# A coupled reservoir, attention and FFN on eight cores: one coarse sweep with the coupling in place of two, and other work order around it

### What is the reference?

```python
def cond(q0, p0, drive_seq, coupling, bias):     # 128 RK4 steps, DT = 0.01, 256 states
    def derivative(q, p, drive):
        dq = q - q ** 3 / 3.0 - p + drive + jnp.tanh(q) @ coupling.T + bias
        dp = 0.08 * (q + 0.7 - 0.8 * p)
        return dq, dp
    ...                                          # q and p clipped to +-20 after each step
    return q_trace                               # [8, 128, 256]

x = x + attn(cond(cond_2048, cond_2048, x, L0_cond_coupling, L0_cond_bias), qkv, o_proj, gamma, beta)
x = x + ffn(cond2(x, cond_2048, Wq, Wk, Wv, Wo), w_gate_up, w_down)
# attn: layer norm, one causal head of 256, o_proj, residual; cond2: attention over 256 channels
# with a key mask; ffn: silu(gate) * up, hidden 1024
```

### What was edited?

PASSES goes from 3 to 2: one coarse sweep is left, and it has the products of the coupling with the tanh of the guess. The guess gets a term linear in time for the bias (`ramp`, made by GpSimd). The coupling is loaded first and x_feat second, and the next loads wait for the coupling; the coupling is cast to f16 by VectorE in place of ScalarE, ahead of the guess; the drive `d_16` is made by GpSimd in place of VectorE. GpSimd makes three of the diagonal matrices at first, ScalarE two, and one follows later. The fillers go from 7, 1, 1, 1, 1 to 6, 1, 1. In the residual the order of the products puts all of the first chunk's ahead of what only the second needs. In the turn d_p is computed ahead of d_th, and its product goes first. `sel8` and `sel` move into the tail. The bound SETTLED is raised from 2^-4 to 2^-3.5.

```diff
@@ -62,8 +62,8 @@
 UNIT_F = 2.0 / DT * SHARE
 UNIT_D = 2.0 / DT
 UNIT_E = 2.0 / STEP * UNIT_F
-PASSES = 3
-MID_UNIT = [UNIT_C, 2.0 * UNIT_C, 2.0 * UNIT_C]
+PASSES = 2
+MID_UNIT = [UNIT_C, 2.0 * UNIT_C]
 KEEP_P = math.exp(-EPS_P * BETA * STEP)
 FEED_P = EPS_P * STEP * math.exp(-EPS_P * BETA * STEP / 2)
 P_TIMES = float(np.float16(SHARE * FEED_P / UNIT_C))
@@ -71,13 +71,13 @@
 P_FROM_1 = -P_SHIFT * (1.0 - EPS_P * STEP / 2 * BETA) * SHARE / P_TIMES
 CORNER = math.sqrt(DT / (12.0 * UNIT_C * COARSE))
 
-WARM = [7, 1, 1, 1, 1]
+WARM = [6, 1, 1]
 WARM_TAIL = [0, 1, 1, 1, 1, 1, 1, 3, 1, 1]
 GUESS_DECAY = 0.25
 STAGES = 4
 
 
-SETTLED = 2.0 ** -4
+SETTLED = 2.0 ** -3.5
 TURNED = 2.0 ** -8
 CURVED = 2.0 ** -3.5
 INSIDE = 15.0
...
@@ -425,6 +426,8 @@
             nc.vector.bn_stats(stats[:, :], psum[:, 3, 0:N]).then_inc(s["stats_done"], 1)
             dve.wait_ge(s["stats_done"], 1)
             nc.vector.bn_aggr(mv[:, :], stats[:, :]).then_inc(s["mv_done"], 1)
+            if not again:
+                nc.vector.tensor_reduce(sel8[:, :], ident[:, :].rearrange("p (h t) -> p t h", t=DK), AX_X, ALU.add).then_inc(sel_done, 1)
             dve.wait_ge(s["rstd_done"], 1)
             nc.vector.tensor_scalar(xn[:, :], psum[:, 3, 0:N], mv[:, 0:1], rstd[:, :], ALU.subtract, ALU.mult).then_inc(s["xn_done"], 1)
 
@@ -433,6 +436,10 @@
             nc.vector.tensor_scalar(xnt[:, 0, :], psum[:, 1, 0:P], gam[:, 0:1], bet[:, 0:1], ALU.mult, ALU.add).then_inc(s["xnt_dve"], 1)
             dve.wait_ge(s["km_done"], 1)
             nc.vector.tensor_scalar(km[:, :], km[:, :], NEG, None, ALU.mult).then_inc(s["km_done"], 1)
+            if not again:
+                dve.wait_ge(sel_done, 1)
+                nc.vector.tensor_copy(sel[:, :].rearrange("p (n r) -> p n r", n=TILES)[:, :, 0:DK],
+                                      sel8[:, None, :].to_broadcast([P, TILES, DK])).then_inc(sel_done, 1)
             dve.wait_ge(s["z_psum"], 1)
             nc.vector.tensor_copy(z[:, 0, :], psum[:, 2, 0:T]).then_inc(s["z_dve"], 1)
             dve.wait_ge(s["s_psum"], 1)
@@ -494,9 +501,9 @@
 
         @block.sync
         def _(sp):
+            sp.dma_start(ct[:, :, :], coupling_t).then_inc(s["ct_in"], 16)
             sp.dma_start(xf[:, :, :], x_feat).then_inc(s["xf_in"], 16)
-            sp.dma_start(ct[:, :, :], coupling_t).then_inc(s["ct_in"], 16)
-            sp.wait_ge(s["xf_in"], 16)
+            sp.wait_ge(s["ct_in"], 16)
             for dst, src in ((wqt, wq_t), (wkt, wk_t)):
                 sp.dma_start(dst[:, :, :], src).then_inc(s["qk_in"], 16)
             for dst, src in ((wvt, wv_t), (wo_sb, wo)):
@@ -517,34 +524,43 @@
             nc.gpsimd.affine_select(out=ident[:, :], in_=ident[:, :], compare_op=ALU.not_equal, fill=1.0,
                                     base=0, pattern=[[-1, P]], channel_multiplier=1).then_inc(s["consts"], 1)
             pool.wait_ge(s["consts"], 1)
-            for i, times in enumerate(DIAGS):
-                nc.gpsimd.tensor_scalar(diag[:, i, :], ident[:, :], times, 0.0, ALU.mult, ALU.add).then_inc(s["diags"], 1)
+            for i in (EIGHTH, BOX, MINUS_P):
+                nc.gpsimd.tensor_scalar(diag[:, i, :], ident[:, :], DIAGS[i], 0.0, ALU.mult, ALU.add).then_inc(s["diags"], 1)
             nc.gpsimd.memset(cgrow[:, :, :, 0:2], 0.0).then_inc(s["zeroed"], 1)
-            pool.wait_ge(s["cond_done"], 2)
-            nc.gpsimd.tensor_copy(cadd[:, :, :, 0], v0[:, None, :, 0].to_broadcast([P, PASSES - 1, NC])).then_inc(s["starts_done"], 1)
-            nc.gpsimd.tensor_copy(cadd[:, :, :, 1], cond_u[:, None, :].to_broadcast([P, PASSES - 1, NC])).then_inc(s["starts_done"], 1)
             nc.gpsimd.memset(eadd[:, :, 0:2], 0.0).then_inc(s["zeroed"], 1)
             nc.gpsimd.memset(dq[:, :, :], 0.0).then_inc(s["zeroed"], 1)
+            pool.wait_ge(s["rate_done"], 1)
+            pool.wait_ge(s["t_done"], 1)
+            for c in range(NC):
+                nc.gpsimd.tensor_scalar(ramp[:, c, :], mid_t[:, :], bias_u[:, c:c + 1], None, ALU.mult).then_inc(s["ramp_done"], 1)
+            pool.wait_ge(s["rate_done"], 2)
+            pool.wait_ge(s["xf_in"], 16)
+            for c in range(NC):
+                nc.gpsimd.tensor_scalar(d_16[:, c, :], xf[:, c, :], bias_d[:, c:c + 1], None, ALU.add).then_inc(s["d_16_done"], 1)
+            pool.wait_ge(s["cond_done"], 2)
+            nc.gpsimd.tensor_copy(cadd[:, :, 0], v0[:, :, 0]).then_inc(s["starts_done"], 1)
+            nc.gpsimd.tensor_copy(cadd[:, :, 1], cond_u[:, :]).then_inc(s["starts_done"], 1)
             pool.wait_ge(s["cond_done"], 3)
             nc.gpsimd.tensor_copy(q_end[:, :, 0], cond_f[:, :]).then_inc(s["starts_done"], 1)
             for to, times in ((id_four, 4.0), (id_curb, -1.0 / (12.0 * UNIT_F))):
                 nc.gpsimd.tensor_scalar(to[:, :], ident[:, :], times, 0.0, ALU.mult, ALU.add).then_inc(s["id_done"], 1)
-            nc.gpsimd.affine_select(out=causal[:, :], in_=causal[:, :], compare_op=ALU.is_ge, fill=MASKED,
-                                    base=0, pattern=[[-1, T]], channel_multiplier=1).then_inc(s["consts"], 1)
 
             last = PASSES - 1
-            pool.wait_ge(s["cq_done"], last)
-            nc.gpsimd.tensor_tensor(fall[:, :, :], cq[:, last - 1, :, 1:M + 1], cq[:, last - 1, :, 2:M + 2], ALU.subtract).then_inc(s["fall_done"], 1)
+            pool.wait_ge(s["ccub_done"], PASSES)
+            nc.gpsimd.tensor_tensor(fall[:, :, :], cq[:, :, 1:M + 1], cq[:, :, 2:M + 2], ALU.subtract).then_inc(s["fall_done"], 1)
             pool.wait_ge(s["fall_done"], 1)
             pool.wait_ge(s["open_sq_done"], 1)
             nc.gpsimd.tensor_tensor(corner[:, :, :], fall[:, :, :], open_sq[:, :, :], ALU.mult).then_inc(s["corner_done"], 1)
             for c in range(NC):
                 pool.wait_ge(s["q_done"], c + 1)
                 nc.gpsimd.tensor_tensor(less[:, c, :], q_end[:, c, 0:T], q_end[:, c, 1:T + 1], ALU.subtract).then_inc(s["less_done"], 1)
-            pool.wait_ge(s["cth_done"], PASSES - 1)
+            pool.wait_ge(s["cth_done"], PASSES)
             nc.gpsimd.tensor_tensor(th_sq[:, :, :], cth[:, last, :, :], cth[:, last, :, :], ALU.mult).then_inc(s["th_sq_done"], 1)
             pool.wait_ge(s["th_sq_done"], 1)
             nc.gpsimd.tensor_scalar(sech[:, :, :], th_sq[:, :, :], -1.0, 1.0, ALU.mult, ALU.add).then_inc(s["sech_done"], 1)
+            nc.gpsimd.tensor_scalar(diag[:, TURN, :], ident[:, :], DIAGS[TURN], 0.0, ALU.mult, ALU.add).then_inc(s["turn_diag_done"], 1)
+            nc.gpsimd.affine_select(out=causal[:, :], in_=causal[:, :], compare_op=ALU.is_ge, fill=MASKED,
+                                    base=0, pattern=[[-1, T]], channel_multiplier=1).then_inc(s["consts"], 1)
             pool.wait_ge(s["both_sq_done"], NC)
             nc.gpsimd.tensor_scalar(open_at[:, :, :], both_sq[:, :, :], -0.5, 1.0, ALU.mult, ALU.add).then_inc(s["swing_done"], 1)
             pool.wait_ge(s["swing_done"], 1)
@@ -557,6 +573,9 @@
         def _(act):
             act.dma_start(small[:, :], small_in).then_inc(s["cond_in"], 16)
             nc.scalar.preload_act_table_set("exp_and_others")
+            act.wait_ge(s["consts"], 1)
+            for i in (ONE, MINUS_FED):
+                nc.scalar.activation(diag[:, i, :], ident[:, :], ACT.Copy, scale=DIAGS[i]).then_inc(s["late_diags"], 1)
             act.wait_ge(s["cond_in"], 16)
             nc.scalar.activation(decay[:, :], cf[:, :], ACT.Square, scale=GUESS_DECAY ** 0.5).then_inc(s["decay_done"], 1)
             act.wait_ge(s["decay_done"], 1)
@@ -565,7 +584,7 @@
                 nc.scalar.activation(guess[:, c, :], mid_t[:, :], ACT.Exp, scale=decay[:, c:c + 1]).then_inc(s["guess_done"], 1)
 
             def squares(r, mid):
-                act.wait_ge(s["cmid_done"], r + 1)
+                act.wait_ge(s["cmid_done"], NC + r)
                 nc.scalar.activation(csq[:, r, :, :], mid, ACT.Square, scale=(2.0 / 3.0 / MID_UNIT[r] ** 3) ** 0.5).then_inc(s["csq_done"], 1)
 
             def tanhs(r, mid):
@@ -581,20 +600,16 @@
                                      scale=v_rate[:, c:c + 1]).then_inc(s["still_done"], 1)
 
             squares(0, v0[:, :, 1:M + 1])
+            tanhs(0, v0[:, :, 1:M + 1])
             act.wait_ge(s["zeroed"], 3)
             grows(0)
-            act.wait_ge(s["ct_in"], 16)
-            nc.scalar.activation(c_16[:, :, :], ct[:, :, :], ACT.Copy, scale=SHARE).then_inc(s["c_16_done"], 1)
             act.wait_ge(s["np_done"], 1)
-            act.wait_ge(s["rate_done"], 2)
-            still_drive(0)
-            squares(1, cmid[:, 0, :, :])
-            tanhs(1, cmid[:, 0, :, :])
-            grows(1)
-            still_drive(1)
+            act.wait_ge(s["rate_done"], 3)
+            for c in range(NC):
+                still_drive(c)
             last = PASSES - 1
-            squares(last, cmid[:, 1, :, :])
-            tanhs(last, cmid[:, 1, :, :])
+            squares(last, cmid[:, :, :])
+            tanhs(last, cmid[:, :, :])
```

(163 more changed lines are left out.)

### Where does the old version spend its time?

How to read it: one execution, slowest core, us unless ns; L and a number is a source line. 1 busy time by engine, 2 the same in 40 slices (tenths; PEclk the granted TensorE clock), 3 DMA queues, 4 the chain that set the end, 5 groups by cost and what they waited for, 6 DMA issues and landing times.

```text
span 42.2 us, 758 instructions; the slowest of 8 cores (41.8 to 42.3 us)
## 1 busy us (share of the span) xinstructions
PE 34.3 (81%) x238; PEld 23.0 (54%) x238; DVE 21.8 (52%) x94; ACT 20.1 (48%) x60; POOL 8.7 (21%) x31
## 2 busy tenths in 40 slices
PE   0699999968799986897779985898798996999510
PEld 0232774654699834762748640872484754888100
DVE  1999737888994967546624034409301044800440
ACT  0936775483699750046620740223988308960000
POOL 4688480023599400002400000000000000000000
PEclk9999999999999999999999999999999999999999
DMA  0191799899997997997960000000000000000012
GB/s 0 26 288 66 225 229 279 232 200 69 56 223 217 264 295 233 427 310 326 442 248 31 8 0 0 0 0 0 0 0 0 0 0 0 8 16 0 0 53 71
DMA packets 1908, 5.11 MB, mean 121 GB/s; under 512 B 352, under 2 KB 1008, under 8 KB 1648
## 3 DMA queue, kind: packets, MB, share of 16 engines
q1 hardware_dynamic: 1760, 5.06, 45.3%
q10 hardware_dynamic: 144, 0.01, 0.2%
HBM read 4.93 MB, written 0.13 MB: 120 GB/s over the span
## 4 chain that ended last, share of the span: by engine, by line
PE 57%; DVE 25%; issue 7%; ACT 6%; DVEq 1%
PE psum L260 11%; PE psum L371 9%; PE psum L340 5%; PE psum L276 3%; PE psum L324 2%; PE psum L286 2%; PE psum L765 2%; PE psum L317 2%; DVE dq L737 2%; PE psum L823 2%; PE psum L299 2%; PE psum L825 2%; PE psum L348 2%; PE psum L282 2%; PE psum L304 2%
## 5 line engine op out<-in xcount | busy, mean ns | idle before, releaser
L260 PE MATMUL psum<-stir 128*128 128x512 f16 x23 | 9.1, 468 | 1.5 <-DVE stir L631 1.5
L260 PEld LDWEIGHTS psum<-stir 128*128 128x128 f16 x23 | 2.7, 122 | 3.2 <-DVE stir L631 1.5
L371 PE MATMUL psum<-w_dn,hid 128*128 128x256 f32 x16 | 3.7, 384 | 0.4 <-DVE hid L477 0.4
L371 PEld LDWEIGHTS psum<-w_dn,hid 128*128 128x128 f32 x16 | 3.0, 190 | 1.0 <-issue 0.6
L340 PE MATMUL psum<-w_gu,head 128*32 128x256 f32 x32 | 1.9, 381 | 0.2 <-DVE head L467 0.2
L777 PE MATMUL psum<-wkt,wqt 128*128 128x256 f32 x8 | 2.1, 380 | 0.0
L521 POOL TENSOR_SCALAR diag<-ident 128x128 f16<-128x128 f32 x6 | 1.9, 316 | 0.5
L777 PE MATMUL psum<-wo_sb,wvt 128*128 128x256 f32 x8 | 1.9, 386 | 0.0
L480 DVE TENSOR_TENSOR y<-psum,x 128x256 f32<-128x256 f32 x1 | 0.4, 425 | 2.9 <-PE psum L371 2.9
L484 POOL TENSOR_TENSOR resid<-xt,qtok 128x256 f32<-128x256 f32 x1 | 0.7, 722 | 5.7 <-ACT qtok L388 5.7
L559 ACT ACT_TABLE_LOAD x1 | 1.3, 1283 | 1.2 <-PEq L1011 1.2
(11 more groups left out here) (207 smaller groups left out, 84.8 us busy)
## 6 DMA issues: line engine op xcount, KB each, us to landing
w_gu<-in_w_gate_up_t SPq DMA_DIRECT2D x1, 2048.0 KB, 13.4
w_dn<-in_w_down_t SPq DMA_DIRECT2D x1, 1024.0 KB, 16.8
ct<-in_coupling_t SPq DMA_DIRECT2D x1, 256.0 KB, 2.8
wqt<-in_wq_t SPq DMA_DIRECT2D x1, 256.0 KB, 2.8
wkt<-in_wk_t SPq DMA_DIRECT2D x1, 256.0 KB, 3.9
wvt<-in_wv_t SPq DMA_DIRECT2D x1, 256.0 KB, 4.7
wo_sb<-in_wo SPq DMA_DIRECT2D x1, 256.0 KB, 5.2
xf<-in_x_feat SPq DMA_DIRECT2D x1, 128.0 KB, 2.3
```

The costliest lines, as they stand in the source:

```text
L260: mm(psum[:, to, :], stir[:, 0:P], stir[:, :], start=True, stop=True)
L371: last = mm(psum[:, Y_BANK, 0:N], hid[:, at, :], w_dn[:, at, :], start=(n == 0 and j == 0), stop=(n == len(GATED_OF) - 1 and j == HALF // ...
```

### How long did it take before?

| | |
|---|---|
| median of 3 runs | 44.22 us (44.13 to 44.53) |
| profiled execution | 44.22 us; span of the slowest core 42.3 us, of the eight 41.8 to 42.3 |
| busy, share of the span | PE 81%, DVE 52%, ACT 48%, POOL 21% |
| granted TensorE clock | 1.000 on all cores |
| issue to landing (core 1) | small 2.6 us, xf 2.4, ct 3.9, wqt 3.9, wkt 5.2 |
| POOL, one 128x128 diag of f16 (L521) | 316 ns mean |

### What was expected?

Up to the turn, one serial chain across TensorE, VectorE and ScalarE was taken to bound the kernel, no stage filled by one engine. Sum: 44.22 - 1.85 - 0.3 - 0.1 + 0.25 + 0.5 = 42.7 us, range 42.1 to 43.5.

### What happened to the run time?

The kernel now needs 2.5% more time.

The changed kernel takes 45.34 us (median of 4 runs, 45.25 to 45.55) against 44.21 us for the kernel before in the same comparison: a ratio of 1.025, 95% interval 1.020 to 1.030. It is slower by 1.13 us, where 42.7 us was forecast. The slowest core's span is 43.4 us (core 3) against 42.3; cores 2 and 7 have 42.6 and 42.4. Ratios leave out the executions that came out slow as a whole (more than 1.5% above the fastest of the same kernel, or one half of the cores held back at a lower clock), so a ratio need not be the quotient of the medians.

The account below looks back on a forecast made before the run.

Parts of the forecast that it names:

- One coarse sweep less saves 1.85 us: Before the turn: removing the second coarse sweep, 1.89 us from one cadd to the next, takes 1.85 us off.
- The head loses 0.25 us: Start to coarse cadd: GpSimd's ramp and drive, 0.3 us a piece, put the cadd at 6.1 to 6.3, not 5.95.
- Nothing was put in for the clock: TensorE's early matmuls: fewer fillers may leave them slower; no time was put into the sum for this.
- its case for the slower side: Late loads 0.5 us, fold holding residual 1.2, half-rate residual matmuls 1: 2.7 against 2.25 saved, 44.7 us; chance of slower 0.03.
- The fold of wqt and wkt waits for the load of wkt and costs 0.5 us: Before the token-major products: fold ends near 10, q_end is ready at 9; 0.5 us lost on slower cores.
- The new order in the residual saves 0.3 us: Residual: its first chunk no longer stands behind the second chunk's three products, 0.11 us each; 0.3 us earlier.
- The turn gains 0.1 us: Turn: p's product no longer comes last, which gains about 0.1 us.

### Why was the prediction wrong?

42.7 us was forecast and 45.34 measured. The coarse sweep that was left out saved its 1.89 us, but two things took 2.9 us: a head that is late by 1.67 us, and TensorE's clock, 1.22 us.

The first leaves 0.2 us of the saving; the second turns that into a loss, so the main cause of the measured outcome is TensorE's clock. The change moves the drive from VectorE, where it was ready at 4.26 us, to GpSimd, where it is ready at 6.55 us, and takes one filler from the front: TensorE has no matmul from 4.2 to 6.7 us. After that pause its matmuls still run at 1.2 GHz until about 12 us (a filler of 512 columns takes 0.43 us; at 2.4 GHz 0.21), just where the changed kernel has its chain in TensorE's queue. With 12 fillers at the front in place of 6 and nothing else changed, the kernel took 43.90 us in place of 45.34. This 1.44 us is more than the whole loss of 1.13. And the kernel before, with 1 filler in place of 7, took 44.59 us in place of 44.14. The Trainium skill, "TensorE: Matmul & The Clock Gate", section "What's actually happening", says that "the default state is throttled, and activity releases the throttle"; the traces agree: the first fillers take 0.43 us each in every run, and on two cores of the changed kernel the rate doubled at about 7.1 us and was back at half from some 8.1 to 11.5 us (granted clock 0.50).

Point by point:

- **One coarse sweep less saves 1.85 us: right.** From one cadd to the next it was 1.89 us, and nothing of the sweep is left.
- **The head loses 0.25 us: mis-sized, and the largest miss in the traces; it lost 1.67.** Four terms sum to it. `small`, with bias and condition, landed 0.6 us later (3.3 us from issue in place of 2.6) beside a 256 KB first load in place of one of 128 KB; with the loads in the old order it landed after 2.2 to 2.4 us. The ramp took GpSimd 1.03 us, on the chain ahead of the drive. The drive took GpSimd 1.21 us where VectorE had needed 0.58. From drive to cadd it then is 0.6 us less, since no fillers and four box products fewer stand in between. The prediction priced each piece of GpSimd at 0.3 us, which is what GpSimd takes for 128 columns with a constant as scale; the pieces measured 0.37 to 0.68 us (ramp) and 0.60 to 0.63 us (drive). They take their scalar from a tensor, one for each partition; that this is the reason is likely, but no run separates it. With the ramp on VectorE alone the kernel took 44.62 us, 0.72 less.
- **Nothing was put in for the clock: the term left out of the sum, and the one edit that gives back the whole loss.** The prediction said that fewer fillers may leave early matmuls slower, gave that no price, and counted half rate for 1 us in the residual in its case for the slower side. It struck earlier: the stretch from the last coarse cadd to the fine addend grew from 1.92 to 3.14 us, 1.22 us. With 12 fillers the fine addend came 1.21 us earlier at an unchanged cadd. The sign was in the rows of before: a filler in the chain took 0.43 us at 5.3 us of the span, and later ones 0.21. The rate had only just doubled at the first sweep, after work in TensorE without a pause since 1.5 us.
- **The fold of wqt and wkt waits for the load of wkt and costs 0.5 us: wrong, and in part hidden by the other misses.** The fold was to be wanted near 7.6 us; it was reached only at 10.45, and wkt had landed at 8.7 (issued at 4.23, 4.5 us). It did hold the token-major products, for it ran at half rate (1.71 us), and the first of them came 0.6 us after its operand. Yet that cost nothing further on: from the fine addend to the second radd it is 4.71 us on this core, 4.72 with 12 fillers, and 4.70 on core 0 of the changed kernel, whose fold took 1.03 us since its rate had doubled by then. And where a fold did wait (12 fillers and the ramp on VectorE, core 2: wkt landed at 8.9, the fold started at 8.99 where core 0's started at 8.39), the same stretch again took 4.71 us.
- **The new order in the residual saves 0.3 us: wrong.** It brings forward the first chunk's radd (3.71 us after the fine addend in place of 3.92), not the second's, which waits for the last product of the whole list. From fadd to the second radd it was 4.68 us before and is 4.72 with 12 fillers. The count of products ahead of the last one had not changed. The same numbers show that the new order did not cost the time either.
- **The turn gains 0.1 us: mis-sized.** From the start of the second dq to the addend of the turn it went from 1.34 to 1.30 us, 0.04.

With the ramp on VectorE and 9 fillers, which bridge most of the pause, the changed kernel took 43.32 us, 0.8 us less than the kernel before. Of the forecast gain of 1.5 us half is there once the clock is up. Its head still loses 0.80 us (cadd at 6.75 us in place of 5.95) where 0.25 was forecast, and the 0.3 us of the residual never comes; against that, the 0.5 us for the fold is not paid.

What stays open: when exactly the rate doubles. On two of the eight cores of the changed kernel it had doubled by about 7.1 us, with the same program and the same pause, and on the others only between 10 and 12.4 us. The Trainium skill ("TensorE: Matmul & The Clock Gate", same section) says that this moment varies, by half a microsecond either way, with the phase of a window that does not restart with the kernel. That the cores differ fits it; that they differ by 3 us and more is beyond that figure, and no run here tests the reason.

### What carries over to other kernels?

When a change moves the operand of the first real matmul, look at what TensorE does until then, and size the fillers by when that operand is ready. Too few leave the next stages at half rate; too many stand ahead of it in the queue (with the ramp on VectorE, 12 gave 43.86 us where 9 gave 43.32). Read TensorE's level at the start of a kernel from the durations of equal matmuls. Price an instruction from one of the same form, scalar operand included, not from the engine's cheapest. And in a reordered list ask which instruction comes last, not which comes first.

### What did the runs show of the hardware?

- The column of the granted clock showed 1.00 where the matmuls ran at the 1.2 GHz level before their first rise (512 columns in 0.43 us). It showed the half rate (0.50) on cores that had risen once and fallen back (2 and 7 of the changed kernel, mean clock 0.96).
- After 9 fillers and a pause of some 0.4 us the rate had doubled by about 7.5 us on all eight cores. After 6 fillers and a pause of 2.5 us it doubled only past 10 us on six of eight, and after 6 fillers and a pause of 1.7 us only past 9 us on seven of eight.
- GpSimd took 0.60 to 0.63 us for a tensor_scalar of 128x128 from f32 to f16 with a scalar for each partition (0.93 at most with VectorE busy beside it), and mostly 0.30 us with constants. A piece of 33 columns with such a scalar took 0.37 to 0.38 us alone and up to 0.69 us near VectorE's cast of the coupling. With the loads in the old order that cast starts at 3.71 to 3.98 us on four cores, and the two pieces of the ramp take 0.83 to 1.00 us there; on the four cores where it starts at 4.08 us or later they take 0.73. The Trainium skill, "SBUF — State Buffer", section "Who interferes with whom", says that a cast or tensor_scalar of VectorE can take the pair of ports that it shares with GpSimd, and that the engine that comes second is then blocked; these numbers agree with it.
- A load of 8 KB landed 2.2 to 2.7 us after its issue where the first load beside it was of 128 KB (3.0 on one core of the 24 in three runs), and 2.8 to 3.4 us after it where that was of 256 KB (40 cores in five runs).
